# Two gated attention layers: the attention product moved ahead of the second attention's scores and mix

### Which function is being tuned?

```python
# layer 0: all keys, scores clipped
attn = einsum('bhnd,bhsd->bhns', q, k) * D ** (-0.5)
attn = softmax(clip(attn, -11.0, 11.0), axis=-1)
out = einsum('bhns,bhsd->bhnd', attn, v)
...
# layer 1: head h uses every s-th key, s = STRIDE_LIST[h]
scores = einsum('btd,bsd->bts', Q[:, h], K[:, h, ::s, :]) * scale
head_outs.append(einsum('bts,bsd->btd', softmax(scores, axis=-1), V[:, h, ::s, :]))
...
x = x + tanh(g_xattn[0]) * layer0_attention(layernorm(x), ctx)
x = x + tanh(g_ffn[0]) * layer0_ffn(layernorm(x))
x = x + tanh(g_xattn[1]) * layer1_attention(layernorm(x), ctx)
x = x + tanh(g_ffn[1]) * layer1_experts(layernorm(x))      # top 2 of 16, and a shared part
```

### What does the change do?

In the list for one element, `a_av` moves from behind `a_rden` to right behind `a_den`, on every engine that has a part in it: TensorE (the product) and ScalarE (the copies out of PSUM). Behind it now come the second attention's scores of the next element and their maxima, and the mix of this one. `a_rden`, which TensorE has no part in, stays where it was. Which bank of PSUM holds what, and every wait, are as before.

```diff
                 if b == 0:
                     yield ("a_late", 0)
-                yield ("a_den", b)
+                yield from [("a_den", b), ("a_av", b)]
                 if b + 1 < GB:
                     yield from [("b_scores", b + 1), ("b_shift", b + 1)]
                 if b == 0:
                     yield from [("a_c3t",), ("a_c3",)]
                 yield ("b_mix", b)
-                yield from [("a_rden", b), ("a_av", b)]
+                yield ("a_rden", b)
                 if b < 3:
                     yield [("n_norm_stats",), ("n_norm",), ("a_late_up2",)][b]
```

### What does the profiler show before the change?

How to read it: one execution, slowest core, us unless ns; L and a number is a source line. 1 busy time by engine, 2 the same in 40 slices (tenths; PEclk the granted TensorE clock), 3 DMA queues, 4 the chain that set the end, 5 groups by cost and what they waited for, 6 DMA issues and landing times.

```text
span 399.2 us, 9150 instructions
## 1 busy us (share of the span) xinstructions
PE 381.8 (96%) x3568; PEld 307.6 (77%) x3568; DVE 277.9 (70%) x890; ACT 224.6 (56%) x400; POOL 78.3 (20%) x145
## 2 busy tenths in 40 slices
PE   8999999999999999999999999999999899979797
PEld 8778886566789877877889878878879687767585
DVE  4648756256997786756887867655687768798553
ACT  3776635666666577346666576356664383357330
POOL 3544003040400230600400230602000411401100
PEclk9999999999999999999999999999999999999999
DMA  8853421001121108010223026000113044000000
GB/s 209 200 130 85 107 58 51 0 2 48 35 55 56 54 17 199 27 51 26 57 55 108 2 60 156 26 0 5 55 56 108 0 106 109 29 0 2 2 13 13
DMA packets 23345, 23.67 MB, mean 59 GB/s; under 512 B 5960, under 2 KB 17880, under 8 KB 23176
## 3 DMA queue, kind: packets, MB, share of 16 engines
q1 hardware_dynamic: 23304, 23.10, 22.5%
HBM read 21.82 MB, written 1.28 MB: 58 GB/s over the span
## 4 chain that ended last, share of the span: by engine, by line
PE 74%; DVE 15%; ACT 4%; POOL 2%; issue 2%; DMA 1%; SPq 0%; DVEq 0%; POOLq 0%; ACTq 0%
PE ps L1402 9%; PE ps L1409 8%; PE ps L1757 8%; PE ps L1406 7%; PE ps L1403 7%; PE ps L1544 7%; PE ps L1516 6%; PE ps L1533 4%; PE ps L1668 3%; PE ps L1648 3%; PE ps L1593 2%; DVE b_nrm L986 2%; DVE b_stat L975 2%; PE ps L1555 2%; PE ps L1414 2%
## 5 line engine op out<-in xcount | busy, mean ns | idle before, releaser
L745 POOL TENSOR_TENSOR b_rs<-b_mv,eps 128x4 f32<-128x4 f32 (+1 forms) x13 | 6.4, 491 | 199.8 <-DVE b_mv L980 199.8
L1757 PE MATMUL ps<-down_w,hid 128*128 128x128 f32 x320 | 43.1, 282 | 1.2 <-DVE hid L1187 0.6
L1757 PEld LDWEIGHTS ps<-down_w,hid 128*128 128x128 f32 x320 | 38.4, 191 | 7.1 <-issue 2.6
L1380 ACT ACTIVATE hid<-ps 128x512 f32<-128x512 f32 (+1 forms) x50 | 25.5, 512 | 22.0 <-PE ps L1406 20.4
L943 DVE TENSOR_SCALAR probs<-probs 120x512 f32<-120x512 f32 x64 | 26.6, 432 | 14.8 <-ACT probs L1287 12.7
L1287 ACT ACTIVATE probs<-ps 120x512 f32<-120x512 f32 x64 | 33.0, 603 | 5.6 <-PE ps L1516 5.6
L1293 ACT COPY qT<-ps 128x512 f32<-128x512 f32 x32 | 18.6, 585 | 28.9 <-PE ps L1544 28.9
L1516 PE MATMUL ps<-qT,kT 64*120 64x128 f32 x512 | 32.2, 275 | 0.2
L1516 PEld LDWEIGHTS ps<-qT,kT 64*120 64x120 f32 x512 | 29.2, 180 | 3.8 <-issue 3.8
L1544 PE MATMUL ps<-probs,v 120*64 120x128 f32 x512 | 30.9, 274 | 0.0
L1555 PE MATMUL ps<-wo_s,qT 128*128 128x128 f32 x256 | 30.6, 276 | 0.3 <-DVE qT L954 0.3
(11 more groups left out here) (251 smaller groups left out, 917.1 us busy)
## 6 DMA issues: line engine op xcount, KB each, us to landing
rb<-rden_rows SPq DMA_DIRECT2D x32, 256.0 KB, 3.9
qT<-disp_rows SPq DMA_DIRECT2D x18, 256.0 KB, 4.9
c_in<-in_ctx_dram SPq DMA_DIRECT2D x8, 240.0 KB, 3.6
probs<-disp_rows SPq DMA_DIRECT2D x6, 256.0 KB, 6.6
x_in<-in_x_dram SPq DMA_DIRECT2D x4, 256.0 KB, 3.0
xs<-in_L_xattn_Wkv_dram SPq DMA_DIRECT2D x1, 1024.0 KB, 6.9
hid<-in_L_ffn_w_dram SPq DMA_DIRECT2D x2, 512.0 KB, 6.3
out_dram<-xs SPq DMA_DIRECT2D x3, 256.0 KB, 2.3
```

Source lines behind the costliest of these rows:

```text
L1757: last = pe.matmul(bank(of("down4", h), t)[:, b * D:(b + 1) * D], hid[:, i, b * N:(b + 1) * N], down_w[:, i, :], start=(i == EB and b == f ...
```

### What were the times without the change?

| | |
|---|---|
| time, median of 3 runs | 401.47 us (400.33 to 401.86) |
| the profiled execution's own time | 400.88 us |
| its span | 399.2 us |
| TensorE matmul busy | 381.8 us (96%) |
| TensorE weight load busy | 307.6 us (77%) |
| VectorE busy | 277.9 us (70%) |
| ScalarE busy | 224.6 us (56%) |
| GpSimd busy | 78.3 us (20%) |
| chain that ended last, by engine | TensorE 74%, VectorE 15%, ScalarE 4%, GpSimd 2% |

### Faster or slower?

Run time went up by 2.8%.

The changed kernel takes 412.45 us (median of 4 runs, 412.33 to 413.18) against 401.52 us before, a ratio of 1.0283 with a 95% interval of 1.0265 to 1.0301: 11 us slower. Its profiled span is 410.6 us; before it was 399.2 us.

What follows compares the result with a forecast made beforehand. TensorE was taken to bound the changed loop. Waits of 4.9, 2.1 and some 2.5 us summed to about 9.5, taken as 8.5 for overlap, giving 410.0 us, range 405.0 to 413.5.

Steps and rivals of the forecast that it cites:

- The main cause: Between second attention's scores and transposes: TensorE waits some 0.75 us at six steps, some 0.2 at two, together 4.9 us.
- The merge: At each group's last element the merge waits for ScalarE's copy of the mix: about 0.7 us, three times, 2.1 us.
- The sums: Sums wait for VectorE's later clamps at steps with reciprocals and normalisations: 0.5 to 1.3 us, together some 2.5 us.
- the rounding down: The sum of about 9.5 us was taken as 8.5, since waits of one step may overlap.
- the cost of new neighbours put at nothing: On TensorE in the changed loop: nothing is added or removed, so no term for the moved product's new place.
- the group without a second attention: The first group, which has no second attention, keeps its time.

### Why was the prediction right, and where its sum fell short?

The prediction was slower, 410.0 us, with a range of 405.0 to 413.5; the kernel took 412.45 us against 401.52.

**The main cause held.** The kernel is slower above all because TensorE now waits for the second attention's exponentials, 5.3 us in all. TensorE takes its groups of matmuls in the order of the list. Between the second attention's scores and the transposes of their exponentials stands a chain of 1.29 us of maxima and 1.29 us of subtraction on VectorE and 0.96 us of exponential on ScalarE, about 3.7 us with handovers. Before the change TensorE had the mix (the second attention's product), the first attention's product and its next scores to do meanwhile, 4.71 us. The change took the product's 1.75 us out of that gap, 2.96 us were left, and 0.75 us of waiting was forecast at each of six steps and 0.2 us at two, 4.9 us. The trace marks 0.73 us of idle time at each of the six and 0.17 at the two; from the start of one group to the start of the next it is 0.80 and 0.24 us, together 5.3. With half of each product put back, so that 3.83 us cover the chain, this waiting was gone and the kernel took 403.86 us: 8.8 of the 11 us came back for half of the move (1.0283 less 1.0064, of 401.4 us). With the maxima shortened by 0.68 us instead, the new order gained 4.0 us and the old order nothing clear of zero (a ratio of 0.9988, interval 0.9971 to 1.0005).

**The merge held.** At a group's last element the mix now comes last, and the merge (the transposes of the mix) waits for ScalarE's copy of it; three waits of 0.7 us were forecast, 2.1 us. By the starts of the groups they cost 0.76 us each, 2.3 us. With the old order at the last element alone the waits there fell to the 0.5 us that the kernel before has, and the kernel took 410.51 us.

**The sums held in total.** The first attention's sums wait for clamps on VectorE, which come later because its maxima start later; 2.5 us were forecast, in pieces of 0.5 to 1.3 us. Around the sums the loops grew by 2.3 us: 1.08 us at the step behind the statistics, 0.33 and 0.34 at the two behind the normalisations, and 0.5 in small pieces elsewhere. Idle marks show only 1.3 us of it, since part of the waiting lies in the middle of a group (1.23 us recorded for 1.08) under the recorded ends of matmuls, about 270 ns for each here. Some pieces were smaller than forecast and others weren't forecast, so the near total is in part luck. No run took this term out alone.

**Two steps failed, the rounding down and the cost of new neighbours put at nothing.** From the start of each group to that of the next the three loops that have a second attention grew by 11.05 us (with 0.36 us in front of them, the 11.4 us by which the span grew):

| term | forecast, us | measured, us |
|---|---|---|
| waits for the exponentials | 4.9 | 5.3 |
| waits at the merge | 2.1 | 2.3 |
| around the sums | 2.5 | 2.3 |
| product and mix, each with a new group behind it | none | 1.2 |
| taken off for overlap | -1.0 | 0 |

The first three terms added up to 9.5 us, and 8.5 were taken since waits of one step might overlap. They don't: one engine in order meets the transposes, then the sums, at the end the merge, and the three measured 9.9 us in the loops. The fourth term rests on "nothing is added or removed". Where product and mix stood side by side, the trace has no gap between their weight loads. Apart, each has a gap of 0.17 us behind it, and at each of eight steps the two take 0.15 us more until the next group starts, with the same matmuls. With half of each product put back, product and mix take 0.15 us more a step as well, about half of what that kernel still lost in the loops. Why the gap stands there no run shows.

**A small miss:** the group without a second attention was to keep its time. From the sums of its first element to those of the second it took 7.72 us for 6.99. There TensorE now makes the transposes of the context behind the product, right ahead of the next scores, which wait 0.65 us for ScalarE's copy of these transposes; before, the product lay between. With half of the product between again this step took 7.17 us. The first sums with a second attention start only 0.36 us later (106.10 for 105.74 us): the changed kernel's trace came to the sums of the first element 0.49 us earlier, before any moved piece ran, and lost another 0.1 us further on.

The Trainium skill says in "Perfetto Trace Analysis", section "Identifying the Most-Contended Engine", that matmul busy share is a poor measure of how near TensorE is to its limit, and that the share of weight loads is a better one. By busy time this case agrees: that of the same 3568 matmuls rose from 381.8 to 383.9 us as the kernel slowed by 11 us, while that of the weight loads fell from 307.6 to 306.4 us. The shares both fell by two points, 96% to 94% and 77% to 75%, and don't tell the two measures apart. The same page, section "Tensor Engine Instruction (MATMUL, LD_WEIGHTS)", says that a matmul's end in the trace is computed and not observed. The 11.05 us that the loops grew by the starts, of which idle marks on TensorE give some 8 us, is in line with reading starts rather than ends.

### What carries over to other kernels?

Before moving work along an in-order engine, ask what its old place was hiding: compare the chain on the other engines with the work left in the gap (here 3.7 us against 4.71 before and 2.96 after). Such a loss has a threshold, so moving half (403.86 us) can cost far less than half of moving all (412.45 us). Price a wait from the start of one group to the start of the next, since part of the waits in and behind groups of matmuls isn't recorded as idle, and add the waits of one in-order engine without a discount unless the trace shows that they overlap. Look also at what a moved group stood next to: here two groups that were parted cost 0.15 us a step with no wait at all.

### What was not expected of the hardware?

Four reductions over 60 scores each took 0.61 us on VectorE, where those over 480, 240, 120 and 60 took 1.29 us: with 240 scores for 900 a partition the time only halved. Whether shorter ones would gain more wasn't tried.
